# High and low parts for eleven chunks of the key/value products around l1, and a new order in l1's head and at the ends of l2 and l3

**Profiler page.** One profiled execution on the slowest core, in us unless ns is written; L12 is line 12 of the kernel. 1 busy time (PEld: TensorE's weight loads), 2 busy tenths in 40 slices (PEclk: granted clock), 3 DMA queues, 4 the chain that ended last, 5 costly groups with the idle time before them and its releaser, 6 DMA issues.

```text
span 298.8 us, 4358 instructions; the slowest of 8 cores (297.3 to 298.8 us)
## 1 busy us (share of the span) xinstructions
PE 284.4 (95%) x1331; PEld 190.2 (64%) x1331; DVE 202.0 (68%) x407; ACT 180.4 (60%) x583; POOL 139.1 (47%) x121
## 2 busy tenths in 40 slices
PE   7799999999999999999999999999999999999895
PEld 5268953576766536666677665556657777777664
DVE  2889847324986676689989777785246877763573
ACT  1345236217888456688877555246587988995661
POOL 1508502504544516666676434314362777661352
PEclk9999999999999999999999999999999999999999
DMA  6999604689598593626787675400330666762001
GB/s 163 283 327 331 226 0 140 178 273 291 185 296 273 196 287 114 236 78 225 261 284 260 236 257 181 192 1 3 140 140 0 232 219 257 245 227 90 0 3 35
DMA packets 10230, 55.02 MB, mean 184 GB/s; under 512 B 1056, under 2 KB 2848, under 8 KB 4960
## 3 DMA queue, kind: packets, MB, share of 16 engines
q1 hardware_dynamic: 9920, 54.46, 54.7%
q10 hardware_dynamic: 288, 0.29, 0.4%
HBM read 54.48 MB, written 0.26 MB: 183 GB/s over the span
## 4 chain that ended last, share of the span: by engine, by line
PE 74%; DVE 10%; ACT 4%; issue 4%; DMA 4%; POOL 3%; DVEq 0%; SPq 0%; POOLq 0%; ACTq 0%
PE ps_y L899 7%; PE ps_oT L566 6%; PE ps_s L844 6%; PE ps_oT L876 4%; PE ps_pT L566 3%; PE ps_y L566 3%; PE ps_qb L796 3%; PE ps_qb L798 3%; PE ps_qb L797 3%; PE ps_qT L829 2%; PE ps_y L919 2%; PE ps_y L907 2%; PE ps_y L908 2%; PE ps_qa L796 2%; DMA kv_ring<-in_l_kv 2%
## 5 line engine op out<-in xcount | busy, mean ns | idle before, releaser
L1315 POOL TENSOR_TENSOR w_lo<-w_raw,w_hi 128x512 fp32r<-128x512 f32 (+1 forms) x64 | 87.8, 1387 | 54.6 <-ACT w_hi L1016 35.4
L1016 ACT ACTIVATE w_hi<-w_raw 128x512 fp32r<-128x512 f32 (+1 forms) x124 | 69.7, 621 | 5.2 <-PE ps_y L919 5.1
L1442 DVE TENSOR_TENSOR w_lo<-w_raw,w_hi 128x512 fp32r<-128x512 f32 (+1 forms) x60 | 57.8, 978 | 5.9 <-ACT w_hi L1016 5.5
L1305 POOL TENSOR_TENSOR q_rnorm<-q_meansq,minus_half 128x4 f32<-128x4 f32 x16 | 20.6, 1286 | 32.4 <-DVE q_meansq L1482 32.3
L899 PE MATMUL ps_y<-w_raw,oT_full 128*128 128x512 f32 x64 | 30.1, 593 | 0.0
L907 PE MATMUL ps_y<-w_hi,oT_hi 128*128 128x512 f32 x44 | 24.0, 545 | 0.0
L844 PEld LDWEIGHTS ps_s<-kT_l,qT 128*128 128x128 f32 (+1 forms) x160 | 19.7, 191 | 5.8 <-issue 5.0
L1305 POOL TENSOR_TENSOR k_rnorm<-k_meansq,minus_half 128x2 f32<-128x2 f32 x12 | 8.4, 699 | 30.6 <-DVE k_meansq L1482 30.5
L844 PE MATMUL ps_s<-kT_l,qT 128*128 128x128 f32 (+2 forms) x160 | 21.6, 278 | 0.6
L1193 ACT ACTIVATE scores<-ps_s,minus_max 128x128 f32<-128x128 f32 x48 | 17.0, 377 | 4.9 <-DVE minus_max L1725 4.8
L899 PEld LDWEIGHTS ps_y<-w_raw,oT_full 128*128 128x128 f32 x64 | 11.9, 189 | 9.7 <-issue 8.7
(11 more groups left out here) (288 smaller groups left out, 643.5 us busy)
## 6 DMA issues: line engine op xcount, KB each, us to landing
w_raw<-in_l_q SPq DMA_DIRECT2D x16, 1024.0 KB, 6.2
w_raw<-in_l_o SPq DMA_DIRECT2D x16, 1024.0 KB, 6.0
kv_ring<-in_l_kv SPq DMA_DIRECT2D x8, 1024.0 KB, 8.9
w_raw<-in_l_q SPq DMA_DIRECT2D x4, 768.0 KB, 16.2
w_raw<-in_l_o SPq DMA_DIRECT2D x4, 768.0 KB, 8.0
kv_ring<-in_l_kv SPq DMA_DIRECT2D x2, 768.0 KB, 8.9
f_w<-in_f_ar SPq DMA_DIRECT2D x1, 1296.0 KB, 9.4
small<-in_small SPq DMA_DIRECT2D x1, 594.0 KB, 16.4
```

What stands on the lines that cost most here:

```text
L1016: return act.activation(out, in_, ACT.Copy)
L1305: return pool.tensor_tensor(out, in_, mhalf[:, 0:n], ALU.pow)
L1315: pool.tensor_tensor(lo, raw, hi.bitcast(F32), ALU.subtract).then_inc(sem("w_lo_pool"), 1)
L1442: return dve.tensor_tensor(out, in0, in1, ALU.subtract)
```

**Timings so far.**

| What | Value |
| --- | --- |
| time, median of 3 | 300.96 us |
| the profiled execution: its own time | 300.69 us |
| its span on the slowest core (of all: 297.3 to 298.8) | 298.8 us |
| TensorE busy | 284.4 us, 95% |
| VectorE, ScalarE, GpSimd busy | 202.0, 180.4, 139.1 us |
| TensorE busy from 57 to 66 us (l1's head) | 9.00 of 9.00 us |
| TensorE busy from 66 to 84 us | 17.10 of 18.00 us |
| granted clock, every stretch | 1.00 |
| DMA share from 66 to 84 us, and over 200 to 298 us | 0.81, 0.34 |

**Task.**

```python
x = x + L0_xattn(ln(x), ctx);  x = x + L0_ffn(ln(x))      # F0: 8 experts of rank 16
x = x + L1_xattn(ln(x), ctx);  x = x + L1_ffn(ln(x))      # 16 heads of 96, 4 kv heads, keys: ctx and x
x = x + L2_xattn(ln(x), ctx);  x = x + L2_ffn(ln(x))      # 32 heads of 128, 8 kv heads, keys: ctx, masked
x = x + L3_xattn(ln(x), ctx);  x = x + L3_ffn(ln(x))      # 32 heads of 128, 8 kv heads; a 4-bit dense layer

def L1_xattn(latents, context, Wq, Wk, Wv, Wo):
    hidden = concatenate([context, latents], axis=1)
    q, k, v = latents @ Wq.T, hidden @ Wk.T, hidden @ Wv.T
    attn = softmax(einsum('bkgqd,bksd->bkgqs', q, k) / sqrt(96))
    return reshape(einsum('bkgqs,bksd->bkgqd', attn, v)) @ Wo.T

def L3_ffn(x, packed, scales, zeros, bias):
    return x @ (nibbles(packed) * scales + zeros).T + bias
```

**Modification.** Eleven chunks of jobs are made from high and low parts: chunks 2 and 3 of job 3, chunk 3 of job 4, all of jobs 6 and 7. The high parts are copied by ScalarE (`kv_cut`), the low parts made by GpSimd (8) and VectorE (3). The context's own two parts and the parts of the first two chunks are made ahead of F0's gates. In l1's head `third(0)` and `third(1)` move back by one place each. At the ends of l2 and l3 ScalarE takes the squares of the last group's queries before the exponentials of the group before it, and in l2 VectorE sums the weights at other points.

```diff
+SPLIT_KV = [(3, 2), (3, 3), (4, 3)] + [(6, k) for k in range(KD)] + [(7, k) for k in range(KD)]
+KV_HI, KV_LO = 4, 4
+KV_LO_DVE = (2, 5, 8)
...
@@ TensorE, kv_step
-                last = pe.matmul(kv_bank(j)[:, 0:4 * l.d], (hT if own else cT)[:, k, :], kv_ring[place][:, k, 0:4 * l.d],
-                                 start=k == 0, stop=k == KD - 1)
+                out = kv_bank(j)[:, 0:4 * l.d]
+                i = split_index(j, k)
+                if i is None:
+                    last = pe.matmul(out, (hT if own else cT)[:, k, :], kv_ring[place][:, k, 0:4 * l.d],
+                                     start=k == 0, stop=k == KD - 1)
+                else:
+                    pe.wait_ge(sem(kv_lo_made(i)[0]), kv_lo_made(i)[1])
...
+                    pe.matmul(out, high[:, k, :], hi, start=k == 0, stop=False)
+                    pe.matmul(out, high[:, k, :], lo, start=False, stop=False)
+                    last = pe.matmul(out, low[:, k, :], hi, start=False, stop=k == KD - 1)
...
@@ TensorE, attention
-                third(0)
+                if l is not L1:
+                    third(0)
                 queries_T(n0)
...
-                third(1)
+                third(0 if l is L1 else 1)
                 scores(n0)
+                if l is L1:
+                    third(1)
...
@@ ScalarE
+            def kv_cut(i):
...
+                act.wait_ge(sem(f"kv_in{KV_PLACE[m]}"), 16 * came(m))
...
+                copy(hi, raw).then_inc(sem("kv_hi"), 1)
...
+                if l is L1:
+                    kv_cut(7)
+                    kv_cut(8)
                 if jobs:
                     kv_out(jobs[1])
+                if l is L1:
+                    kv_cut(9)
+                    kv_cut(10)
                 qT_out(n0)
...
-                    if n0 < n < l.end - 2:
+                    if n0 < n < l.end - 1:
                         squares(n + 1)
                     if n > n0:
                         exps(n)
-                    if n0 < n == l.end - 2:
-                        squares(n + 1)
...
             windowed_attention()
+            context_hi()
+            kv_cut(0)
+            kv_cut(1)
             experts(0, F0, ...)
-            attention(L1, lambda: (kv_out(c2 + 1), kv_out(c2 + 2)), lambda: kv_out(c23))
+            attention(L1, lambda: (kv_cut(2), kv_out(c2 + 1), kv_cut(3), kv_out(c2 + 2), kv_cut(4), kv_cut(5), kv_cut(6)),
+                      lambda: kv_out(c23))
...
@@ GpSimd
+                if l is L1:
+                    for i in (7, 9, 10):
+                        kv_low(i)
...
+            pool.wait_ge(sem("cT_hi"), 1)
+            pool.tensor_tensor(cTl[:, :, :], cT[:, :, :], cTh[:, :, :].bitcast(F32), ALU.subtract).then_inc(sem("cT_lo"), 1)
+            kv_low(0)
+            kv_low(1)
             pool.wait_ge(sem("gated"), 1)
...
-            attention(L1, lambda: (key_norms(c2 + 1), key_norms(c2 + 2)), lambda: key_norms(c23))
+            attention(L1, lambda: (key_norms(c2 + 1), kv_low(3), cut_until(q_piece(L1.n0 + 1), 0), key_norms(c2 + 2), kv_low(4), kv_low(6)),
+                      lambda: key_norms(c23))
...
@@ VectorE
...
+                    if l is L2 and n == l.end - 1:
+                        weight_sums(slice(2, 4))
                     cut_until(out, split_chunks(out) - 1)
                     if n > n0 and query > out:
                         cut_until(query, 1)
+                    if l is L2 and n == l.end - 2:
+                        weight_sums(slice(0, 2))
                     if n + 1 < l.end:
                         row_max(n + 1)
...
-                    if l is L2 and n0 + 5 <= n < l.end - 1:
-                        weight_sums(slice(2 * (n - n0 - 5), 2 * (n - n0 - 4)))
...
-                      lambda: (cut_until(1, KD - 1), kT_out(c2), keys_hat(c2 + 1), kT_out(c2 + 1), keys_hat(c2 + 2)),
-                      lambda: kT_out(c2 + 2), nothing, nothing, nothing)
+                      lambda: (cut_until(1, KD - 1), kv_low(2), kT_out(c2), keys_hat(c2 + 1), kT_out(c2 + 1), keys_hat(c2 + 2)),
+                      lambda: (kv_low(5), kT_out(c2 + 2)), nothing, nothing, nothing)
```

More of the change, by code:

```diff
@@ L201, in groups_before, with split_index, kv_chunk_used, kv_lo_made @@
     return L1.end if j < job_of(L3, 3, 0) else L2.end
+SPLIT_KV = [(3, 2), (3, 3), (4, 3)] + [(6, k) for k in range(KD)] + [(7, k) for k in range(KD)]
+KV_HI, KV_LO = 4, 4
+KV_LO_DVE = (2, 5, 8)
+def split_index(j, k):
+    return SPLIT_KV.index((j, k)) if (j, k) in SPLIT_KV else None
+def kv_chunk_used(i):
+    j, k = SPLIT_KV[i]
+    if k == KD - 1:
+        return "kv_mm", j + 1
+    return "kv_chunk_mm", len([c for c in SPLIT_KV[:i + 1] if c[1] < KD - 1])
+def kv_lo_made(i):
+    dve = i in KV_LO_DVE
+    return "kv_lo_dve" if dve else "kv_lo_pool", len([c for c in range(i + 1) if (c in KV_LO_DVE) == dve])
 def last_job_of_piece(m):
@@ L316, in build @@
         assert o2 <= l1_at + 4 * L1.groups * (2 * L1.keys + NB * L1.d)
+        low4_at = o
         low4, o = at("low4", [P, KD, 256], I32, o)
@@ L321, in build @@
         wT3, o = at("f3_w", [P, KD, D], F32, o)
+        f2_at = o
         fw[2], o = at("f2_w", [P, KD, F2.cols], F32, o)
@@ L358, in build @@
         recT, rec_rows = dT[0], K0
+        cTh, o3 = at("ctxT_hi", [P, KD, P], F32R, low4_at)
+        cTl, o3 = at("ctxT_lo", [P, KD, P], F32R, o3)
+        kv_hi, kv_lo = [None] * KV_HI, [None] * KV_LO
+        for s in range(KV_HI):
+            kv_hi[s], o3 = at(f"kv_hi{s}", [P, D], F32R, o3)
+        for s in range(KV_LO):
+            kv_lo[s], o3 = at(f"kv_lo{s}", [P, D], F32R, o3)
+        assert o3 <= f2_at
         ps = {}
@@ L416, in build, with kv_parts @@
         RSTD_OF = {phase: i + 1 for i, phase in enumerate((0, 1, 2, 3, 5, 6, 7))}
+        def kv_parts(i):
+            j, k = SPLIT_KV[i]
+            l, p, own = KV_JOBS[j]
+            c = slice(0, 4 * l.d)
+            return kv_ring[KV_PLACE[piece_of(l, p)]][:, k, c], kv_hi[i % KV_HI][:, c], kv_lo[i % KV_LO][:, c]
         def used(i):
@@ L565, in kv_step @@
                         pe.wait_ge(sem("x_done"), AT[LATE[j].name])
-                last = pe.matmul(kv_bank(j)[:, 0:4 * l.d], (hT if own else cT)[:, k, :], kv_ring[place][:, k, 0:4 * l.d],
-                                 start=k == 0, stop=k == KD - 1)
+                out = kv_bank(j)[:, 0:4 * l.d]
[5 more added lines that the diff above has]
+                    pe.wait_ge(sem(kv_lo_made(i)[0]), kv_lo_made(i)[1])
+                    if own:
+                        pe.wait_ge(sem("hT_lo"), AT_INDEX[l.name])
+                    else:
+                        pe.wait_ge(sem("cT_lo"), 1)
+                    raw, hi, lo = kv_parts(i)
+                    high, low = (hTh, hTl) if own else (cTh, cTl)
+                    pe.matmul(out, high[:, k, :], hi, start=k == 0, stop=False)
+                    pe.matmul(out, high[:, k, :], lo, start=False, stop=False)
+                    last = pe.matmul(out, low[:, k, :], hi, start=False, stop=k == KD - 1)
+                    if k < KD - 1:
+                        last.then_inc(sem("kv_chunk_mm"), 1)
                 if k == KD - 1:
@@ L1036, in cut_until, with context_hi @@
                     done[0] += 1
+            def kv_cut(i):
+                j, k = SPLIT_KV[i]
+                l, p, own = KV_JOBS[j]
+                m = piece_of(l, p)
+                act.wait_ge(sem(f"kv_in{KV_PLACE[m]}"), 16 * came(m))
+                if i >= KV_HI:
+                    name, count = kv_chunk_used(i - KV_HI)
+                    act.wait_ge(sem(name), count)
+                raw, hi, lo = kv_parts(i)
+                copy(hi, raw).then_inc(sem("kv_hi"), 1)
+            def context_hi():
+                act.wait_ge(sem("ctxT_in"), 16)
+                act.wait_ge(sem("x_done"), 1)
+                copy(cTh[:, :, :], cT[:, :, :]).then_inc(sem("cT_hi"), 1)
             def kv_out(j):
@@ L1322, in norm_rstd, with kv_low @@
                 power(rstd[:, :], ve[:, :], 1).then_inc(sem("ln_rstd"), 1)
+            def kv_low(i):
+                pool.wait_ge(sem("kv_hi"), i + 1)
+                if i >= KV_LO:
+                    name, count = kv_chunk_used(i - KV_LO)
+                    pool.wait_ge(sem(name), count)
+                raw, hi, lo = kv_parts(i)
+                pool.tensor_tensor(lo, raw, hi.bitcast(F32), ALU.subtract).then_inc(sem("kv_lo_pool"), 1)
             def key_norms(j):
@@ L1442, in sub, with kv_low @@
                 return dve.tensor_tensor(out, in0, in1, ALU.subtract)
+            def kv_low(i):
+                dve.wait_ge(sem("kv_hi"), i + 1)
+                if i >= KV_LO:
+                    name, count = kv_chunk_used(i - KV_LO)
+                    dve.wait_ge(sem(name), count)
+                raw, hi, lo = kv_parts(i)
+                sub(lo, raw, hi.bitcast(F32)).then_inc(sem("kv_lo_dve"), 1)
             def norm(phase):
@@ L1772, in attention @@
                     kT_out(jobs[0])
+                    if l is L1:
```

(1 more changed line is left out.)

**Outcome.** Run time went down by 0.57%.

The changed kernel takes 299.64 us (median; 301.0 us for the kernel before beside it), a ratio of 0.9943 with a 95% interval of 0.992 to 0.9966, so about 1.7 us faster. The forecast was 298.6 us in a range of 297.4 to 300.4. The ratio leaves out executions in which cores showed a lower granted clock (two of ten here, one of ten before), and in the first four experiments several cores had one throughout, mostly in l3, so those times stand beside 305.89 us for the kernel before in the same runs, and their stretches are compared on cores at full clock.

The account below looks back on a forecast made before the run. TensorE was taken to bound the kernel where the change acts, in l1's head. Gains of 1.3 + 0.2 + 0.8 + 0.4 = 2.7 us, less 0.3 us given back, led to a forecast of 298.6 us, range 297.4 to 300.4.

Parts of the forecast that it names:

- A 512-column chunk gets 0.17 us cheaper, one of 384 columns 0.1 us: l1's head, TensorE: three fp32r passes take 0.69 us instead of 0.86, or 0.54 instead of 0.645.
- job 3's two chunks bring nothing: l1's head: no gain from them, since job 4 behind them already waits for its weights' DMA.
- 1.3 us remain: l1's head: one chunk of job 4, four of job 6, four of job 7 save 0.17 + 0.4 + 0.7 us.
- Copies and subtractions fall into idle time of ScalarE and GpSimd: Making the high and low parts was claimed to fall into these engines' idle time; no size of its own.
- the softmax stays hidden: l1's head: job 7's new places put first scores ahead of one more chunk, so softmax should still be hidden.
- a short wait of 0.2 us closes: l1's head: the short wait at job 7's moved chunks closes, an estimated gain of 0.2 us.
- l2's end, 0.8 us by the waits of 0.45 and 0.37 us: TensorE's waits for last queries and last probabilities, both behind a VectorE weight sum, go; together 0.8 us.
- l3's, 0.4 us: l3's end: squares no longer follow the exponentials, closing TensorE's 0.4 us wait for the last queries.
- The strongest way to the other side: l1's head: late parts hold TensorE some 3 us, about 302 us; chance of slower by over 0.5%: 0.08.
- 0.3 given back for late parts: Deduction of 0.3 us from the summed gain, for parts that come late.

Follow-up runs that it names:

- the first four experiments: Kernel before with l2/l3 end orders only: 304.29 us; changed kernel without them: 305.69; with GpSimd subtractions moved off F0's gates: 303.04; off l1's first maximum: 303.41.

**Why the time came out within the forecast, for reasons half other than those given.**

The main cause of the measured gain is the new order at the ends of l2 and l3: with it alone, and no high and low parts, l2 went from 80.16 to 78.8 us and the stretch from l3's norm to the end from 97.36 to 96.8 us, about 1.9 us in all (on the cores at full clock). The eleven chunks from parts brought nothing in sum: in the medians of the cores F0 and l1's head took 0.04 us more than before, although TensorE's work there had become cheaper, and with the parts alone l2 took 80.1 us, as before.

- *A 512-column chunk gets 0.17 us cheaper, one of 384 columns 0.1 us; job 3's two chunks bring nothing, because job 4 waits for its DMA; 1.3 us remain.* The prices held. From job 4's start to the first scores it took 14.27 us instead of 15.92 (medians), 1.65 us less, about what the cheaper chunks of jobs 4, 6 and 7 ahead of the scores and the one chunk moved behind them add up to (0.17 + 0.4 + 0.17 + 0.86 = 1.6 us). Job 4's wait was read from one core, and it holds only on some: four of the eight cores had none before, and three had none after. On those the two chunks of job 3 brought 0.33 us (2.65 us from l1's norm to job 4, 2.98 us before), on the others a wait of up to 0.8 us took it back, so that the medians are 3.16 and 3.08 us. The slowest cores, which make the kernel's time, wait in either kernel.
- *Copies and subtractions fall into idle time of ScalarE and GpSimd, the softmax stays hidden, and a short wait of 0.2 us closes; 1.5 us in all for l1's head.* This is the step that failed. The engines that took the new work were idle; the engine beside them was not free of it. In F0 VectorE's first instruction of the gates, 128x8, took 1.06 us instead of 0.17 because it started inside GpSimd's subtractions and ended with them, and the gates came 0.61 us later. Behind l1's first scores the instruction that negates the maximum, 128x4, took 1.03 instead of 0.17 us in the same way, the first probabilities came 0.9 us later against the scores, and the short wait ahead of them grew from 0.16 to 0.66 us. With job 3 plain again and the context's subtraction moved behind the gates, that stretch went back from 5.72 to 5.11 us and the instruction to 0.17; with other subtractions moved away from the maximum, the other stretch went from 5.45 to 4.64 us and its instruction to 0.17. With the second move TensorE started the probabilities without a wait. The saving of 1.5 us was thus real and given back in two places. Both moves were tried apart, not together.
- The Trainium skill, page "SBUF — State Buffer", section "Who interferes with whom", says that VectorE and GpSimd share a pair of ports as an exclusive lock, so that whichever comes second fully blocks, where VectorE has two SBUF inputs while GpSimd reads SBUF, or is in a mode that uses both ports. The trace agrees with that: the 128x8 addition, with two SBUF inputs, ended at 44.01 us and GpSimd's subtraction at 43.99. The 128x4 instruction has one input, and no row shows whether it ran in such a mode; it too ended with a subtraction, at 70.07 against 70.05 us. The runs show that moving the subtractions ends the delay; they do not show the ports themselves. The same section says that a reduction on this chip never contends, and here the maximum over the scores took 0.69 us inside GpSimd's subtractions, and as long where GpSimd had none under way.
- *l2's end, 0.8 us by the waits of 0.45 and 0.37 us; l3's, 0.4 us.* The mechanism held, the size did not: 1.37 and 0.58 us. A wait in the trace is counted from the modelled end of the matmul ahead, and where nothing waits its successor starts before that end: of two transposes the first has a record of 0.38 us, and the second starts 0.21 us behind its start. That step was 0.89 us before, so that a charged wait of 0.45 us was worth 0.68; before the last probabilities 0.37 us were worth 0.52 (from 1.42 to 0.90 us between the last products and the transpose). The two make 1.20 of the 1.37 us, and the rest is spread over steps beside them.
- In l2 the prediction put both waits down to the weight sum. For the last probabilities that was right: with the sums moved alone that wait was gone, and l2 took 0.60 us less. The wait for the last queries had two causes side by side, the weight sum and the late squares: with the sums moved alone, or the squares moved alone, it stayed 0.45 us; only with both was it gone. l3 has no such sum, and there the squares alone gave 0.56 us.
- *The strongest way to the other side, late parts that hold TensorE for 3 us.* The trace shows no wait of TensorE for a part of these chunks, on any core. The loss came by way of VectorE, and was 1.5 us.

So the terms, 1.5 us for l1's head, 0.8 and 0.4 for the two ends and 0.3 given back for late parts, in sum 2.4 us, became 0 + 1.4 + 0.6 us. The range held because the two errors went against each other, and that was luck.

**What to carry to other kernels.**

Work that is put on an idle GpSimd is not free where VectorE is on the path: look in the timeline for the small VectorE instructions of a chain (gates, maxima, norms), and keep GpSimd's long subtractions out of the moments where those start. A VectorE record that is much longer than that of the same instruction elsewhere can be such a wait, which the chain of waits shows as work (1.07 us of VectorE here). Where a wait has two causes, undo both before judging either: apart the two changes gave 0.7 us in l2, together 1.37. And look at a wait for a DMA on every core: half of the cores had none here.

**What the runs showed of the hardware.**

A 128x8 addition of VectorE lasted six times as long (1.06 against 0.17 us) when it started inside a GpSimd subtraction on 512 columns, and its record holds the waiting, so VectorE's busy time rises with it. A maximum over 128x512 scores took 0.69 us inside such a subtraction and as long without one. Three fp32r passes of 512 columns took 0.69 us where the plain f32 chunk took 0.86.
